# Phases of four column tiles, with each chunk's PSUM sum over two blocks, in a two-layer graph kernel

## Chip, cores and metric

One Trainium2 chip, the same program on its 8 cores, each with its own inputs. The metric is the device time in microseconds of the slowest core, the median of several runs. The cores don't exchange data: core c computes rows 512 c to 512 c + 511 of the result, and for that the whole first layer.

## What is computed

x is 4096 x 256 and adj 4096 x 4096, float32. Cut to its core, the reference is

```python
def layer0(x, adj, w):
    dinv = (sum(adj, axis=1) + 1.0) ** -0.5
    aug = dinv[:, None] * (adj + eye) * dinv[None, :]
    return relu(aug @ x @ w)
x = layernorm(x + layer0(x, adj, w0))
x = layernorm(x + layer1(x, adj, ...))   # attention over adj, adj @ (x @ W), gates
```

Layer 0 needs the degree of each of the 4096 nodes (a row sum of adj) before that node's row of x @ w may be used, and the sum over all nodes.

## The kernel before

Nodes stand in 32 tiles of 128, adj's rows (the outputs of layer 0) in 8 chunks of 512 columns of the transposed matrix. Layer 0 is `agg[chunk] += sta[tile].T @ block[tile, chunk]`, with `sta` the tile's rows of x @ w scaled by dinv. Every operand is split in a high and a low float32r part, and three matmuls (high x high, high x low, low x high) replace one: ScalarE writes `part_hi` (`high`, L858), VectorE `part_lo` (`low`, L591), and likewise `sta_hi` (L865) and `sta_lo` (L631).

The tiles are taken in phases (`PHASES`, L40). A phase runs its tiles over all 8 chunks; each chunk's sum over the phase's tiles grows in two PSUM banks (two halves of 256 output columns), `bank_l` and `bank_a` in turn, and `keep` (L605; L603 in phase 0) adds it into `agg` in SBUF on VectorE. So each chunk costs two additions of 128x512 a phase. Before, phases of two tiles run up to tile 16, phases of four tiles from 16 to 24, and one of eight at the end (24 to 32), which is interleaved with layer 1's work. `groups` (L71) cuts a phase into units ("blocks" of adj): up to four tiles of one chunk. `plan` (L118) lists the units; a "Y" unit computes x @ w for some tiles of the next phase (`y_batch`, L505), and `EARLY_Y` (L84) tells how many phases get theirs before phase 0.

Degrees. A node tile's row sum has two parts. Columns from the start of its own phase on are read as plain rows of adj in pieces of 1024 columns (`row_pieces` L76; `load_row` on SyncE, L371; `row_sum` with an accumulating activation on ScalarE, L843). Columns to the left of that are already in SBUF as blocks of earlier phases: GpSimd adds the block's tiles into `deg_left` (`left_sum`, L980, with a drain behind each add, L982 and L984), and TensorE closes them with a matmul against ones (`left_degrees`, L501). A unit whose chunk is still to come is "summed". GpSimd also adds the identity to the diagonal squares of adj (L967) before ScalarE may convert that block, and takes the power -1/2 (`roots`, L989).

The end of a phase. The next phase's `sta` needs its degrees. `AHEAD` = 3 units before the end VectorE runs `degrees` (L620, L624) behind that unit's `low` and the `keep` of the unit two before; GpSimd runs `roots` one unit later in its own order; ScalarE writes `sta_hi` behind its last `high` of the phase; VectorE writes `sta_lo` behind its last `low`, then the `keep` of the unit two before the last, then the next phase's first `low`. TensorE waits for `sta_ready` at the phase's start, and for the bank's `keep` at the first unit of a chunk (L468).

Queues are in order and written out by hand. SyncE issues all loads in the order of `phase_steps` (L202): a unit's block, then its share of the next phase's row pieces, all of which are placed before the last 3 units. There are buffers for 6 two-tile blocks in `raw` (RAW), 6 two-tile parts (PARTS) and 4 row pieces. A block load waits (L388, L390) for `low` and, if summed, for GpSimd's sum of the block that had the buffer; a row piece waits for `row_sum` of four pieces before. ScalarE takes `high` and `row_sum` in the same order. `XT_LOADS` (L86) places loads of x transposed for the Y units in a phase, at its third unit, behind the wait for `rows_ready` (L377) if they reach the last four tiles of `nodes`. `SETUP` (L87) names the phase with the set-up of layer 1's scores: constants are loaded at the end of the phase before, VectorE builds `a_rep` (L716) after it, TensorE multiplies (`score_setup`, L537, which makes `rows_ready`) before the last unit of phase SETUP, and VectorE copies the result after that phase (L721, L724).

Of the kernel before, what the change touches and what calls it, by code (L numbers as in the profile page):

```python
# [30 lines left out]
P = 128  # L31
TILES = N // P
CHUNK = 512
CHUNKS = N // CHUNK
RT = CHUNK // P
# [1 line left out]
EPS = 1e-5  # L37
SLOPE = 0.01

PHASES = [(0, 2), (2, 4), (4, 6), (6, 8), (8, 10), (10, 12), (12, 14), (14, 16), (16, 20), (20, 24), (24, 32)]  # L40
LAST = len(PHASES) - 1
FIRST_SUMMED = 1
LAG = 3
# [5 lines left out]
def phase_of(tile):  # L49
    return next(k for k, (a, b) in enumerate(PHASES) if a <= tile < b)  # L50


def chunks_of(k):

    a, b = PHASES[k]
    return range(a // RT, (b - 1) // RT + 1)
# [13 lines left out]

def groups(k):  # L71
    a, b = PHASES[k]
    return [(t, min(t + RT, b)) for t in range(a, b, RT)]


def row_pieces(k):  # L76

    a, b = PHASES[k]
    first = a * P if a >= FIRST_SUMMED * RT else 0
# [1 line left out]

EARLY_Y = 4  # L84

XT_LOADS = [(0, 2, -2), (2, 8, -1), (8, 12, 3), (12, 16, 5), (16, 20, 6), (20, 24, 8), (24, 32, 9)]  # L86
SETUP = 6  # L87

X_LOADS = [(0, 8, 0), (8, 24, 3), (24, 32, 6)]

# [27 lines left out]
def plan():  # L118

    units = [Unit("Y", b=b) for k in range(EARLY_Y) for b in batches_of(k)]  # L120
    for k in range(LAST):
        of_phase = [Unit("L", k, i, g) for i in chunk_order(k) for g in range(len(groups(k)))]
        for m, b in enumerate(batches_of(k + 1) if k + 1 >= EARLY_Y else []):
            of_phase.insert(4 + 2 * m, Unit("Y", b=b))
        units += of_phase


# [99 lines left out]
def two_layers(nc, x, xt, rows, blocks, own, w0, w_sa, w_sat, a_cols, w_gc, b_gc, w_sum, w_self, b_ab, eye, out):  # L227
    with ExitStack() as ctx:
# [9 lines left out]
        nodes = sb("nodes", [P, TILES, D])  # L238
# [8 lines left out]
        deg_left = sb("deg_left", [P, CHUNKS - FIRST_SUMMED, CHUNK])  # L247
# [47 lines left out]
        bank_e = [psum("bank_e0"), psum("bank_e1")]  # L295
        bank_t = [psum("bank_t0"), psum("bank_t1")]
# [8 lines left out]
        y_kept = sem("y_kept")  # L305
# [30 lines left out]
        def raw_block(u):  # L336
            return raw[:, u.place * 2 * CHUNK:u.place * 2 * CHUNK + u.width]
# [13 lines left out]
        def banks_of(u):  # L351
            if u.kind == "L":
                return {"l": bank_l, "a": bank_a, "e": bank_e}[u.bank]
            if u.kind == "Y" and u.n < START[0]:
                return [(bank_e + bank_t)[u.n]]
            return bank_a if u.kind == "A" else bank_e

        def sta_slot(u, t):
# [229 lines left out]
        def _(dve):  # L588
# [106 lines left out]
                low(u)  # L695
            for u in UNITS[:START[0]]:
                dve.wait_ge(unit_used, u.n + 1)
                dve.tensor_copy(nodes[:, u.tiles[0]:u.tiles[1], :].rearrange("p t d -> p (t d)"),
                                banks_of(u)[0][:, 0:u.width]).then_inc(y_kept, 1)
            degrees(0)  # L700
            low(UNITS[START[0]])
            stationary_low(0)
            for k in range(LAST):
# [9 lines left out]
                if k == SETUP - 1:  # L713
                    dve.wait_ge(consts_in, 16 * len(consts))
                    for s in range(2 * H):
                        ins = dve.tensor_scalar(a_rep[:, s, :], ones[:], a_sb[:, s:s + 1], None, ALU.mult)  # L716
# [112 lines left out]
            for g in range(2):  # L829
                dve.wait_ge(root_done, CHUNKS + g + 1)  # L830
                for r in range(2 * g, 2 * g + 2):
                    ins = normalise(val[:, r, :], r)
# [128 lines left out]
        def _(pool):  # L961
# [7 lines left out]

            def left_sum(u):  # L970
                raw_loaded(pool, u)
                first = max(0, PHASES[u.k][1] - RT * u.i) * P
                to = deg_left[:, u.i - FIRST_SUMMED, first:]
                tile = [raw_block(u)[:, t * CHUNK + first:(t + 1) * CHUNK] for t in range(u.count)]
                if u.k == 0:
                    terms = [(tile[0], tile[1])] + [(to, b) for b in tile[2:]]
                else:
                    terms = [(to, b) for b in tile]
                for n, (p, q) in enumerate(terms):
                    ins = pool.tensor_tensor(to, p, q, ALU.add)  # L980
                    if n < len(terms) - 1:
                        pool.drain()  # L982
                ins.then_inc(sums_done, 1)
                pool.drain()  # L984
# [104 lines left out]
```

## Time and profile before

| | |
|---|---|
| median of 3 runs | 577.86 us (577.2 to 578.46) |
| the profiled execution's own time | 576.86 us |
| its span on the slowest core (core 7) | 575.0 us (the 8 cores: 570.7 to 575.0) |
| TensorE matmul busy | 502.9 us, 87% (ends modelled, so an upper value) |
| VectorE busy | 450.5 us, 78% |
| ScalarE busy | 329.0 us, 57% |
| GpSimd busy | 282.8 us, 49% |
| moved by DMA | 124.64 MB, mean 217 GB/s |
| mean granted TensorE clock on core 7 | 0.969 |

All rows are of core 7, the slowest, and of one profiled execution; times in them are microseconds from the span's start. PE is TensorE, PEld its weight loads, DVE VectorE, ACT ScalarE, POOL GpSimd, SP SyncE; a q behind a name is that engine's sequencer. A busy share is a mean over stages with different limits, so the stages are looked at one by one. Phases begin, on TensorE, at 29.0, 66.5, 94.3, 123.7, 151.7, 177.2, 203.2, 229.3, 260.9, 308.3 and 360.1 us.

### The profile page before, as it was taken

Reading aid. Unit: us, or ns where it says so; the run is one execution under the profiler, and the core shown is the slowest. Engines: PE = TensorE matmul, PEld = TensorE weight load, DVE = VectorE, ACT = ScalarE, POOL = GpSimd, SP = SyncE. Lnnn points to the kernel's source line nnn. Section 1 sums busy time; section 2 is a strip of 40 time slices with the busy share of each in tenths; the row PEclk is TensorE's granted clock in tenths of the full one; section 3 lists DMA queues with packets and bytes.
Section 4 is the critical chain, followed back from the end, with each engine's and each line's share of the span. In section 5 each row is a group of like instructions: output and inputs, shape, how many; then the busy total and the mean of one; then the engine's idle time right before and its main releaser. Section 6 shows DMA issues by size and latency. Waiting matters only on the chain.

```text
span 575.0 us, 6695 instructions; the slowest of 8 cores (570.7 to 575.0 us)
## 1 busy us (share of the span) xinstructions
PE 502.9 (87%) x2282; PEld 412.6 (72%) x2282; DVE 450.5 (78%) x627; ACT 329.0 (57%) x443; POOL 282.8 (49%) x214
## 2 busy tenths in 40 slices
PE   5169787889898989979999999999899998989894
PEld 4147665667687877858888888888688777867683
DVE  3136979797889999898676577569999998898835
ACT  4655756564846749464564366256777394856601
POOL 0114989899999978295253410035340725417001
PEclk9778999999999999999999999999999999999798
DMA  8999996999899999977699487974253372320000
GB/s 217 244 299 334 278 308 174 324 311 318 228 332 261 299 310 271 326 236 253 221 248 338 104 304 258 319 268 156 74 220 134 123 246 79 141 74 1 0 2 36
DMA packets 30530, 124.64 MB, mean 217 GB/s; under 512 B 4000, under 2 KB 5536, under 8 KB 24864
## 3 DMA queue, kind: packets, MB, share of 16 engines
q1 hardware_dynamic: 30496, 124.21, 68.3%
q8 instruction: 18, 0.29, 0.2%
q14 instruction: 16, 0.13, 0.1%
HBM read 123.67 MB, written 0.52 MB: 216 GB/s over the span
## 4 chain that ended last, share of the span: by engine, by line
PE 30%; POOLq 22%; issue 19%; DVE 10%; POOL 9%; DMA 5%; ACT 4%; DVEq 1%; SPq 0%; ACTq 0%
PE bank_a L489 13%; PE bank_l L489 13%; POOLq L984 11%; POOLq L982 9%; POOL deg_left L997 5%; DVE part_lo L591 4%; DMA pieces<-in_rows 4%; DVE agg L605 2%; DVE sta_lo L631 2%; PE bank_e L517 2%; DMA raw<-in_blocks 1%; POOL dinv L989 1%; ACT part_hi L858 1%; PE bank_e L489 1%; ACT pieces L900 1%
## 5 line engine op out<-in xcount | busy, mean ns | idle before, releaser
L591 DVE TENSOR_TENSOR part_lo<-raw,part_hi 128x1024 fp32r<-128x1024 f32 (+1 forms) x104 | 184.4, 1773 | 55.3 <-ACT part_hi L858 54.7
L858 ACT ACTIVATE part_hi<-raw 128x1024 fp32r<-128x1024 f32 (+1 forms) x104 | 143.6, 1387 | 113.5 <-POOL raw L967 31.1
L980 POOL TENSOR_TENSOR deg_left<-deg_left,raw 128x512 f32<-128x512 f32 (+1 forms) x100 | 176.9, 1769 | 20.7 <-DMA raw<-in_blocks 7.0
L489 PE MATMUL bank_l<-part_hi,sta_hi 128*128 128x512 f32 x288 | 116.2, 404 | 26.2 <-ACT sta_hi L865 12.5
L489 PE MATMUL bank_a<-part_hi,sta_hi 128*128 128x512 f32 x272 | 108.3, 398 | 26.6 <-DVE agg L605 17.1
L489 PE MATMUL bank_l<-part_hi,sta_lo 128*128 128x512 f32 x288 | 114.0, 397 | 0.0
L489 PE MATMUL bank_l<-part_lo,sta_hi 128*128 128x512 f32 x288 | 114.0, 396 | 0.0
L489 PE MATMUL bank_a<-part_lo,sta_hi 128*128 128x512 f32 x272 | 106.6, 392 | 0.0
L489 PE MATMUL bank_a<-part_hi,sta_lo 128*128 128x512 f32 x272 | 106.5, 392 | 0.0
L843 ACT ACTIVATE pieces<-pieces 128x1024 f32<-128x1024 f32 (+3 forms) x80 | 77.7, 971 | 32.3 <-DMA pieces<-in_rows 31.6
L997 POOL TENSOR_TENSOR deg_left<-deg_left,nodes 128x256 f32<-128x256 f32 x32 | 35.8, 1149 | 101.5 <-ACT deg_left L882 101.5
L489 PEld LDWEIGHTS bank_l<-part_hi,sta_hi 128*128 128x128 f32 x288 | 55.0, 191 | 40.8 <-DVE part_lo L591 13.0
L489 PEld LDWEIGHTS bank_a<-part_hi,sta_hi 128*128 128x128 f32 x272 | 51.6, 190 | 42.9 <-issue 25.7
L489 PEld LDWEIGHTS bank_l<-part_hi,sta_lo 128*128 128x128 f32 x288 | 55.1, 191 | 12.2 <-DVE sta_lo L631 0.3
L489 PEld LDWEIGHTS bank_l<-part_lo,sta_hi 128*128 128x128 f32 x288 | 55.1, 192 | 11.4 <-DVE part_lo L591 0.6
L605 DVE TENSOR_TENSOR agg<-bank_l,agg 128x512 f32<-128x512 f32 x84 | 54.4, 682 | 9.2 <-PE bank_l L489 8.0
L489 PEld LDWEIGHTS bank_a<-part_hi,sta_lo 128*128 128x128 f32 x272 | 51.5, 189 | 11.0
L489 PEld LDWEIGHTS bank_a<-part_lo,sta_hi 128*128 128x128 f32 x272 | 51.6, 190 | 10.3
L605 DVE TENSOR_TENSOR agg<-bank_a,agg 128x512 f32<-128x512 f32 x74 | 47.9, 680 | 3.2 <-PE bank_a L489 3.2
L989 POOL TENSOR_TENSOR dinv<-degp,half 128x2 f32<-128x2 f32 (+2 forms) x11 | 14.8, 1344 | 70.7 <-DVE degp L624 43.9
L489 PE MATMUL bank_e<-part_hi,sta_hi 128*128 128x512 f32 x80 | 33.0, 413 | 4.1 <-DVE part_lo L591 4.1
L631 DVE SCALAR_TENSOR_TENSOR sta_lo<-nodes,dinv,sta_hi 128x256 fp32r<-128x256 f32 x32 | 31.3, 1031 | 4.0 <-ACT sta_hi L865 4.0
(114 smaller groups left out, 598.3 us busy)
## 6 DMA issues: line engine op xcount, KB each, us to landing
pieces<-in_rows SPq DMA_DIRECT2D x66, 512.0 KB, 9.8
raw<-in_blocks SPq DMA_DIRECT2D x64, 512.0 KB, 9.7
raw<-in_blocks SPq DMA_DIRECT2D x32, 1024.0 KB, 7.2
raw<-in_own SPq DMA_DIRECT2D x8, 1024.0 KB, 5.1
pieces<-in_rows SPq DMA_DIRECT2D x8, 256.0 KB, 8.9
nodes<-in_xt SPq DMA_DIRECT2D x4, 512.0 KB, 8.7
nodes<-in_x SPq DMA_DIRECT2D x2, 1024.0 KB, 9.0
nodes<-in_x SPq DMA_DIRECT2D x1, 2048.0 KB, 15.5
```

Source lines behind the costliest of these rows:

```text
L489: ins = pe.matmul(banks[h][:], sta[:, s, h * P:(h + 1) * P], mov[:, cols], start=first and n == 0, stop=last and n == len(order) - 1)
L517: ins = pe.matmul(banks_of(u)[j // 2][:, (j % 2) * D:(j % 2 + 1) * D], sta[:, at], mov[:, h, :], start=h == 0 and m == 0, stop=h == H - 1 ...
L591: dve.tensor_tensor(part(part_lo, u), source(u), part(part_hi, u).bitcast(F32), ALU.subtract).then_inc(lo_ready, 1)
L605: dve.tensor_tensor(agg[:, u.i, h, :], banks[h][:], agg[:, u.i, h, :], ALU.add).then_inc(kept[h], 1)
L631: ins = dve.scalar_tensor_tensor(out=sta_lo[:, t % STA, :], in0=nodes[:, t, :], scalar=dinv[:, t:t + 1], in1=sta_hi[:, t % STA, :].bitcast ...
L843: act.activation(piece, piece, ACT.Copy, accum_out=deg_parts[:, st, w:w + 1]).then_inc(row_done, 1)
L858: act.activation(part(part_hi, u), source(u), ACT.Copy).then_inc(hi_ready, 1)
L980: ins = pool.tensor_tensor(to, p, q, ALU.add)
L982: pool.drain()
L984: pool.drain()
L989: pool.tensor_tensor(dinv[:, a:b], degp1[:, a:b], half[:, 0:b - a], ALU.pow).then_inc(dinv_ready, 1)
L997: pool.tensor_tensor(val[:, r, :], val[:, r, :], nodes[:, RT * c + r, :], ALU.add).then_inc(added, 1)
```

## The change

The phases between tile 4 and tile 16 become four tiles wide, as those from 16 to 24 are. Non-last phases are cut into units of two tiles throughout, so a chunk has one unit in phases 0 and 1 and two units (g = 0 and 1) in the others, which accumulate in the same banks before one `keep`. For tiles 16 to 24 this halves the blocks that were four tiles wide. The last phase keeps blocks of four tiles. There are then 8 phases: (0,2), (2,4), five of four tiles and (24,32); called phases 0 to 7, of which 2 to 6 have four tiles. Y batches for tiles 4 to 24 cover four tiles each, 12 batches become 8, the places of XT_LOADS, EARLY_Y and SETUP follow the new numbering, and the half-width sums of `left_sum` in chunks 1 to 3 go, since a phase now begins where a chunk begins. RAW, PARTS, PIECES and AHEAD are as they were.

```diff
-PHASES = [(0, 2), (2, 4), (4, 6), (6, 8), (8, 10), (10, 12), (12, 14), (14, 16), (16, 20), (20, 24), (24, 32)]
+PHASES = [(0, 2), (2, 4), (4, 8), (8, 12), (12, 16), (16, 20), (20, 24), (24, 32)]
 def groups(k):
     a, b = PHASES[k]
-    return [(t, min(t + RT, b)) for t in range(a, b, RT)]
+    step = RT if k == LAST else 2
+    return [(t, t + step) for t in range(a, b, step)]
-EARLY_Y = 4
-
-XT_LOADS = [(0, 2, -2), (2, 8, -1), (8, 12, 3), (12, 16, 5), (16, 20, 6), (20, 24, 8), (24, 32, 9)]
-SETUP = 6
+EARLY_Y = 3
+
+XT_LOADS = [(0, 2, -2), (2, 8, -1), (8, 12, 2), (12, 16, 3), (16, 20, 4), (20, 24, 5), (24, 32, 6)]
+SETUP = 5
         for m, b in enumerate(batches_of(k + 1) if k + 1 >= EARLY_Y else []):
-            of_phase.insert(4 + 2 * m, Unit("Y", b=b))
+            of_phase.insert(8 + 4 * m, Unit("Y", b=b))
             if u.kind == "Y" and u.n < START[0]:
-                return [(bank_e + bank_t)[u.n]]
+                return [bank_e[0:1], bank_e[1:2], bank_t][u.n]
                 dve.wait_ge(unit_used, u.n + 1)
-                dve.tensor_copy(nodes[:, u.tiles[0]:u.tiles[1], :].rearrange("p t d -> p (t d)"),
-                                banks_of(u)[0][:, 0:u.width]).then_inc(y_kept, 1)
+                t0, t1 = u.tiles
+                for j in range(0, t1 - t0, 2):
+                    ins = dve.tensor_copy(nodes[:, t0 + j:t0 + j + 2, :].rearrange("p t d -> p (t d)"), banks_of(u)[j // 2][:])
+                ins.then_inc(y_kept, 1)
             def left_sum(u):
                 raw_loaded(pool, u)
-                first = max(0, PHASES[u.k][1] - RT * u.i) * P
-                to = deg_left[:, u.i - FIRST_SUMMED, first:]
-                tile = [raw_block(u)[:, t * CHUNK + first:(t + 1) * CHUNK] for t in range(u.count)]
+                to = deg_left[:, u.i - FIRST_SUMMED, :]
+                tile = [raw_block(u)[:, t * CHUNK:(t + 1) * CHUNK] for t in range(u.count)]
```

## Rows read from the trace of the kernel before

**Rows 1.** The chain of waits from 59 to 170 us: start, us, what
```profile
by line: POOLq L984 45.9%; POOLq L982 38.3%; issue 8.6%; POOL dinv L989 3.5%; POOLq L1020 2.6%; POOL raw L967 1.6%; POOL deg_left L980 1.1%
...
100.74 0.13 issue
```

**Rows 2.** Timeline of TensorE: start, us, what; in brackets the idle time before
```profile
66.51 0.39 PE L489 MATMUL bank_l<-part_hi,sta_hi 128*128 128x512 f32 x1
66.74 0.39 PE L489 MATMUL bank_l<-part_lo,sta_hi 128*128 128x512 f32 x1
...
91.15 0.47 PE L489 MATMUL bank_a<-part_hi,sta_hi 128*128 128x512 f32 x1 [2.56 <-DVE agg L605]
```

**Rows 3.** Busy time by phase: stretch, length, PE, PEld, DVE, ACT, POOL, clock, DMA, GB/s
```profile
29.00:66.50 37.50, 28.23 (x96) 20.85 (x97) 24.07 (x29) 24.43 (x36) 17.08 (x13) 0.83 0.99 309
66.50:94.30 27.80, 23.23 (x101) 18.13 (x100) 23.24 (x28) 13.90 (x22) 24.58 (x18) 1.00 0.82 248
94.30:151.70 57.40, 47.85 (x213) 38.10 (x214) 48.89 (x59) 35.27 (x53) 51.53 (x34) 1.00 0.94 292
151.70:203.20 51.50, 47.78 (x226) 39.53 (x224) 48.30 (x62) 32.46 (x52) 47.70 (x30) 1.00 0.98 292
203.20:260.90 57.70, 53.17 (x248) 44.33 (x249) 53.88 (x65) 34.59 (x53) 39.72 (x25) 0.97 0.88 275
260.90:308.30 47.40, 47.40 (x226) 39.83 (x225) 36.83 (x33) 25.99 (x31) 17.73 (x13) 1.00 0.84 258
308.30:360.10 51.80, 51.39 (x258) 43.63 (x257) 32.52 (x36) 27.55 (x32) 14.54 (x9) 1.00 0.69 246
```

**Rows 4.** SyncE's own waits: us in total, times, longest
```profile
SPq L390 <- POOL deg_left L980: 77.6, 23, 14.1
```

**Rows 5.** Groups by form: busy us, mean ns of one, idle before
```profile
L980 POOL TENSOR_TENSOR deg_left<-deg_left,raw 128x512 f32<-128x512 f32 x94 | 171.7, 1827 | 19.8 <-DMA raw<-in_blocks 7.0 <-issue 5.4
L605 DVE TENSOR_TENSOR agg<-bank_l,agg 128x512 f32<-128x512 f32 x84 | 54.4, 682 | 9.2 <-PE bank_l L489 8.0
L631 DVE SCALAR_TENSOR_TENSOR sta_lo<-nodes,dinv,sta_hi 128x256 fp32r<-128x256 f32 x32 | 31.3, 1031 | 4.0 <-ACT sta_hi L865 4.0
L865 ACT ACTIVATE sta_hi<-nodes,dinv 128x256 fp32r<-128x256 f32 x32 | 13.9, 499 | 10.6 <-POOL dinv L989 10.6
```

**Rows 6.** Timelines of SyncE and ScalarE in phase 1
```profile
61.03 0.33 SPq L371 DMA_DIRECT2D pieces<-in_rows  x1
...
79.59 1.06 ACT L858 ACTIVATE part_hi<-raw 128x1024 fp32r<-128x1024 f32 x1 [1.24 <-DMA raw<-in_blocks]
```

**Rows 7.** Timelines of VectorE and TensorE at the end at 260.9 us
```profile
242.62 0.17 DVE L620 TENSOR_REDUCE degp<-deg_parts 128x4 f32<-128x20 f32 x1
...
249.99 5.78 DVE L631 SCALAR_TENSOR_TENSOR sta_lo<-nodes,dinv,sta_hi 128x256 fp32r<-128x256 f32 x4
...
256.89 2.28 DVE L591 TENSOR_TENSOR part_lo<-raw,part_hi 128x2048 fp32r<-128x2048 f32 x1
...
256.52 0.77 PE L489 MATMUL bank_a<-part_hi,sta_hi 128*128 128x512 f32 x1 [4.12 <-DVE agg L605]
257.08 0.63 PE L489 MATMUL bank_a<-part_lo,sta_hi 128*128 128x512 f32 x1
257.51 0.63 PE L489 MATMUL bank_a<-part_hi,sta_lo 128*128 128x512 f32 x1
```

**Rows 8.** Timeline of VectorE at the end at 203.2 us
```profile
198.28 3.04 DVE L716 TENSOR_SCALAR nodes<-ones,a_sb 128x128 f32<-128x128 f32 x4
```

**Rows 9.** DMA issues: count, KB each, median us to landing
```profile
nodes<-in_xt SPq DMA_DIRECT2D x1, 1024.0 KB, 16.0
```

**Rows 10.** Timeline of VectorE at the end at 360.1 us
```profile
342.10 0.18 DVE L620 TENSOR_REDUCE degp<-deg_parts 128x8 f32<-128x40 f32 x1
...
350.05 3.25 DVE L631 SCALAR_TENSOR_TENSOR sta_lo<-nodes,dinv,sta_hi 128x256 fp32r<-128x256 f32 x8 [0.89 <-ACT sta_hi L865]
...
354.42 2.28 DVE L591 TENSOR_TENSOR part_lo<-raw,part_hi 128x2048 fp32r<-128x2048 f32 x1
```

## The prediction

> **What bounds the kernel now.** I read the chain of waits first, then busy time by phase, then the timelines around a phase's end, because the change moves those ends. Phase boundaries were taken from the timeline of TensorE, at the first matmul of each phase. From 59 to 170 us the chain is wholly GpSimd: column-sum adds (L980, shown through the drains L982 and L984 that close them) and almost nothing else [rows 1]. Phase 1 and the phases of tiles 4 to 12 are thus not TensorE's: matmuls start every 0.227 us [rows 2], so a block of two tiles (12 matmuls) costs 2.72 us, and a phase of four tiles with its Y batch of 24 matmuls (3.0 us, and 0.7 us before the next block) has 16 x 2.72 + 3.7 = 47.2 us of TensorE work. Phase (16,20) takes just that, 47.4 us. Tiles 4 to 8 take 57.4, 8 to 12 51.5, 12 to 16 57.7 [rows 3]: 25 us over the floor. SyncE in turn waits for those adds 77.6 us in all before it may reload a block's buffer [rows 4], and the DMA engines are 94 and 98% busy at 292 GB/s from 94 to 203 us [rows 3]. So GpSimd and DMA set the first third together, TensorE the rest up to 360 us, with stalls at phase ends.
>
> **What the change removes.** Per pair of phases joined (three pairs), 16 of 32 PSUM-to-agg additions go: 48 x 0.68 = 33 us of VectorE [rows 5]. VectorE is busy 48.9 of 57.4 us and 53.9 of 57.7 us there, which looks like a bound but is no link of the chain before 170 us [rows 1, 3]. Directly I count it at nothing: it is gained through waits that end on L605. The wait that counts is the last block of a phase: it needs the bank of two chunks before, whose L605 stands behind sta_lo (L631) in VectorE's queue; TensorE stood 2.56 us for it before 91.15 us [rows 2], and the ends of phases 1 to 4 and 7 each show such a wait. With two blocks per chunk, the last block (g=1) takes no new bank, so this stall goes at the ends of phases 2 to 6 of the new list; it stays at those of 0 and 1, which don't change.
>
> Here a rule bears on the sum. GpSimd's adds last 1.83 us in the mean [rows 5]. The Trainium skill (SBUF — State Buffer, Who interferes with whom) says that a VectorE instruction with two SBUF inputs contends with GpSimd's reads, and one with a single SBUF input does not. L605 reads a PSUM bank and agg: by this rule the 48 removed additions give GpSimd nothing, and the L591 subtractions (two SBUF inputs), whose number per tile is unchanged, go on slowing it. Without the rule, 16 fewer in tiles 4 to 8 could save GpSimd up to 16 x 0.68 = 11 us there.
>
> **Phase 1, tiles 2 and 3 (was 27.8 us).** It must now bring in the row sums of four tiles, not two: 16 pieces instead of 8, 3.67 MB more (2 x 3584 columns x 512 bytes), at 309 GB/s, the rate of the stretch with 99% DMA share [rows 3], 11.9 us. They are not spread but all come in its first five steps, 3 or 4 a block, and ScalarE's and SyncE's queues are in order, so the next block's part_hi stands behind them. In before, the first row piece that needs a freed buffer is issued at 61.03 us and the block after all rows is converted at 79.59 us [rows 6]. Followed piece by piece at 1.75 us each (0.524 MB at 300 GB/s), with four piece buffers, that conversion comes at some 89 us: +9. The phase's chain then has two more sta_hi and sta_lo tiles, 2 x 0.5 and 2 x 1.03 us [rows 5]: +3. Sum +12. Bounds: +5, if the 18% of DMA share left idle in that phase takes up 5 us of the bytes, and +18, if four pieces in flight don't fill the engines.
>
> **Phase 2, tiles 4 to 8 (57.4).** Blocks of 8.4 MB, rows of 6.3, xt 0.5: 15.2 MB, 52 us at the 292 GB/s of that stretch. GpSimd: 24 full adds; 12 blocks x 3.9 us (two adds of 1.83 us [rows 5] with a pause of 0.13 us behind each [rows 1]) and some 5 us of diagonal and root: 52. TensorE 47.2. The three end together at 52 to 56; I take 54: -3.4.
>
> **Phase 3, tiles 8 to 12 (51.5).** 14.1 MB (47 us), ten summed blocks (44 us), TensorE 47.2 plus the stall below: 50, -1.5.
>
> **The new stall at a phase's end.** AHEAD stays 3 units, which are now 3 x 2.72 us. degrees() runs on VectorE behind the L605 of the block five from the end, that is 4 x 2.72 - 1.4 = 9.4 us before the phase ends. The chain after it for four tiles, from the end at 260.9: L620 at 242.62, four L631 5.78 us, the next block's L591 at 256.89 [rows 7], 14.3 us, less some 2.5 us lost there to a late sum and late part_hi; so 12 against 9.4: 2.6 us of stall at the ends of phases 2 to 5. Bounds: 0 (L631 at the 0.41 us each of the last end [rows 10]) and 5.
>
> **Phase 4, tiles 12 to 16 (57.7).** 47.2 + 2.6; a_rep (L716, 3.04 us on VectorE between phases [rows 8]) moves with SETUP to this end and now adds to a wait that is already due: +3.0; a gap of 4.12 us was followed by matmuls at 0.43 us instead of 0.227, and cost 1.7 us [rows 7]: +1.7. Sum 54.5: -3.2 (-7 to 0). **Phase 5, tiles 16 to 20 (47.4).** Its blocks are halved and the kernel before has no stall here. 47.2 + 1.9 (the score matmuls) + 2.6 + 1.3 (score_rows on VectorE): 53.0, +5.6 (+2 to +8). **Phase 6, tiles 20 to 24 (51.8).** TensorE has 43.5 + 6.3 = 49.8. SyncE's load of xt for tiles 24 to 32 now waits for rows_ready, made near the end of phase 5, and holds every block and row piece behind it. That transfer of 1 MB took up to 16 us to land in before [rows 9]; the wait ends some 6 us before phase 6, and the block is needed 5 us into it: 0.5 us (0 to 6). Its end has eight tiles: L620 at 342.10, next L591 at 354.42 and 2.3 us long [rows 10]: 14.6 us and 0.7 to the first matmul, against a lead that was three blocks of 5.4 us and is now 9.4: stall 6.0. Sum 49.8 + 0.5 + 6.0 = 56.3: +4.5 (0 to +8).
>
> Phase 0 and the last phase run as before: 0. Y batches, diagonal and roots keep their number or are joined: within 0.5 us. Six half-width adds fewer on GpSimd (5 us) are in phases 2 to 4 above. Sum: +12 - 3.4 - 1.5 - 3.2 + 5.6 + 4.5 = +14.0. On the span of 575.0 us, with 576.86 us as the profiled run's own time, that is 590.9; the median of the runs lies 1.0 above the profiled run: 591.9.
>
> **Rivals.**
> A, faster. The chain at a phase's end fits into 9.4 us, because VectorE, with 16 additions less a phase, reaches it early and L631 finds GpSimd idle (0.41 us a tile, as at 350 us). For: VectorE's share falls by a fifth. Against: degrees() waits for TensorE's own block, not for VectorE's backlog, and GpSimd has started the next phase's sums at each end but the last. It decides where the chain for four tiles takes less than 9.4 us. Then phase 2 is 52, 3 47.5, 4 50.2, 5 49.1, 6 50.3 and phase 1 +8 of bytes: +8 - 5.4 - 4 - 7.5 + 1.7 - 1.5 = -8.7: 569.
> B, hardly any change: stalls come as forecast but phase 1 pays only what its idle DMA share doesn't cover (+5), and the SETUP stall overlaps the other: +14 - 7 - 4 = +3, about 581.
> C, worse: in phase 2 the run of 12 summed blocks outruns the six block buffers, so TensorE waits for loads that wait for adds, in phase 3's start too: 58 and 53, and phase 1 +18: +14 + 4 + 3 + 6 = +27, 605.
>
> **Chances.** Forecast with its bounds (583 to 599) 0.57, A 0.18, B 0.15, C 0.10. The range leaves out most of A and the far part of C: 577 to 604. A difference of 0.2%, some 1.2 us, is about what a measurement of this kernel can tell from none. Faster 0.20 (A and the low end of B), the same 0.06, slower 0.74.
>
> **What the profile after would show.** Phase 1 of 38 to 43 us with ScalarE waiting on row pieces; phase 2 at 52 to 56 us with DMA share near 1 and GpSimd in the chain; no L605 wait of TensorE ahead of a phase's last block from phase 2 on, but one at the first block of phases 3 to 7, behind L631 and L591, of 2 to 3 us and 5 to 6 us into phases 5 and 7; L605 with some 112 instead of 160 additions; L980's mean still near 1.8 us. I am wrong if phase 1 grows by less than 7 us, or if phases begin without a wait; the first would be the DMA's room, the second an AHEAD that suffices.

## The result and the profile after

The changed kernel takes 602.2 us (median of 4 runs, 600.63 to 603.54); the kernel before, measured beside it, 578.16 us (4 runs, 577.2 to 578.7). The ratio is 1.0417 with a 95% interval of 1.0385 to 1.0449: slower by 24.0 us, where 591.9 us, 14.0 us slower, was forecast. The profiled execution took 603.54 us; its slowest core is now core 6.

The head of its page, then core 1 and core 6 of the view by core (span, mean granted TensorE clock):

```profile
span 601.6 us, 6635 instructions; the slowest of 8 cores (586.1 to 601.6 us)
...
PE 516.6 (86%) x2282; PEld 421.8 (70%) x2282; DVE 434.9 (72%) x586; ACT 331.6 (55%) x456; POOL 262.2 (44%) x205
```

```profile
core 1: 586.1 us, clock 0.957
...
core 6: 601.6 us, clock 0.944
```

The cores lie 15.5 us apart; before it was 4.3 (570.7 to 575.0). So part of the loss is spread: the mean over the cores went from 572.7 to 593.7 us, +21.0, the slowest one from 575.0 to 601.6, +26.6. The stages below are means of the 8 cores for that reason, each from the first matmul of a phase to that of the next, one profiled execution per kernel (the forecasts are differences worked out on core 7; a gap at the start of a phase counts to the phase before):

| stage | before | after | difference | forecast |
|---|---|---|---|---|
| start and tiles 0-2 | 67.4 | 67.7 | +0.3 | 0 |
| 2-4 (phase 1) | 26.7 | 42.2 | **+15.5** | +12 |
| 4-8 (phase 2) | 56.3 | 55.4 | -0.9 | -3.4 |
| 8-12 (phase 3) | 51.5 | 50.5 | -1.0 | -1.5 |
| 12-16 (phase 4) | 57.9 | 53.2 | -4.7 | -3.2 |
| 16-20 (phase 5) | 47.4 | 50.9 | +3.5 | +5.6 |
| 20-24 (phase 6) | 51.4 | 59.1 | **+7.7** | +4.5 |
| 24-32 (last phase) to the end | 214.1 | 214.8 | +0.7 | 0 |

Busy time by phase on core 6, phases 1 to 6, in the columns of [rows 3]:

```profile
70.10:114.00 43.90, 30.34 (x106) 23.04 (x105) 26.24 (x31) 26.19 (x42) 27.96 (x19) 0.81 0.96 297
114.00:168.70 54.70, 48.13 (x226) 39.76 (x224) 42.32 (x38) 31.84 (x48) 45.63 (x30) 1.00 0.81 266
168.70:218.30 49.60, 49.30 (x225) 40.90 (x225) 40.59 (x40) 30.53 (x46) 37.52 (x24) 0.97 0.87 274
218.30:274.60 56.30, 49.49 (x224) 40.86 (x225) 42.76 (x44) 32.35 (x46) 37.46 (x26) 0.97 0.79 251
274.60:325.50 50.90, 50.88 (x233) 42.61 (x234) 38.42 (x43) 20.72 (x31) 17.00 (x13) 0.97 0.52 178
325.50:387.20 61.70, 53.77 (x258) 44.31 (x256) 36.50 (x45) 33.07 (x43) 11.03 (x9) 0.97 0.75 253
```

Against [rows 3], phase 1 turned from a stage with room (DMA share 0.82) into one of transfers: share 0.96 at 297 GB/s, and the granted clock fell from 1.00 to 0.81 (in the mean of the cores from 0.97 to 0.83) as TensorE stood still between blocks. In phases 2 to 4 VectorE's load went down by 6.6 to 11.1 us a phase (core 7 before, core 6 after), and the DMA share too, to 0.81, 0.87 and 0.79, but the phases became only 0.9 to 4.7 us shorter in the mean. Phase 6 takes 61.7 us with TensorE busy 53.8.

The additions of `keep` are now L606. There are 112, as forecast, instead of 160. TensorE's waits for them, all within phase 1 (us, times, longest):

```profile
PE bank_a L490 <- DVE agg L606: 9.9, 3, 5.5
PE bank_l L490 <- DVE agg L606: 3.6, 2, 2.5
```

From phase 2 on no matmul waits for a `keep`, where the kernel before lost 17.9 us in 12 such waits from tile 4 to tile 16. What took their place is in TensorE's timeline, at the last block of phase 1 and at the first blocks of phases 3 and 5:

```profile
108.70 0.77 PE L490 MATMUL bank_a<-part_hi,sta_hi 128*128 128x512 f32 x1 [5.49 <-DVE agg L606]
...
168.70 0.62 PE L490 MATMUL bank_l<-part_hi,sta_hi 128*128 128x512 f32 x1 [4.84 <-DVE part_lo L592]
...
274.62 0.71 PE L490 MATMUL bank_l<-part_hi,sta_hi 128*128 128x512 f32 x1 [4.03 <-issue]
```

The wait before 168.70 is the forecast one; VectorE's timeline shows its chain:

```profile
156.43 0.16 DVE L621 TENSOR_REDUCE degp<-deg_parts 128x4 f32<-128x20 f32 x1
...
160.62 5.64 DVE L632 SCALAR_TENSOR_TENSOR sta_lo<-nodes,dinv,sta_hi 128x256 fp32r<-128x256 f32 x4 [1.52 <-ACT sta_hi L868]
166.19 1.27 DVE L606 TENSOR_TENSOR agg<-bank_l,agg 128x512 f32<-128x512 f32 x2
167.39 2.34 DVE L592 TENSOR_TENSOR part_lo<-raw,part_hi 128x1024 fp32r<-128x1024 f32 x2
```

From L621 to the first matmul it takes 12.3 us. Over the phases this gap came out uneven: 5.0 us on all cores at the start of phase 3, 0 to 1.5 at phase 4, 4.2 at phase 5, none at phase 6, 2.3 at phase 7. (Gaps in the text are counted from start to start of two matmuls, less 0.227 us; the brackets in the lines show up to 0.2 us less.)

In phase 1 the `keep` that TensorE waits for is late because VectorE, whose queue it stands in, waits for ScalarE, and ScalarE for row pieces. Who waited for whom from 70 to 114 us (us, times, longest):

```profile
DVE part_lo L592 <- ACT part_hi L861: 16.7, 5, 5.1
...
ACT pieces L846 <- DMA pieces<-in_rows: 12.1, 9, 2.9
```

The pieces stand in ScalarE's queue ahead of the blocks' conversions (timeline of ScalarE):

```profile
78.36 1.06 ACT L846 ACTIVATE pieces<-pieces 128x1024 f32<-128x1024 f32 x1 [2.89 <-DMA pieces<-in_rows]
...
86.74 1.06 ACT L846 ACTIVATE pieces<-pieces 128x1024 f32<-128x1024 f32 x1 [2.88 <-DMA pieces<-in_rows]
...
91.74 1.06 ACT L846 ACTIVATE pieces<-pieces 128x1024 f32<-128x1024 f32 x1 [0.79 <-DMA pieces<-in_rows]
...
94.20 1.06 ACT L861 ACTIVATE part_hi<-raw 128x1024 fp32r<-128x1024 f32 x1 [0.69 <-DMA raw<-in_blocks]
```

The block behind all 16 pieces, the sixth of the phase, is converted at 94.20 us, 24.1 us after the phase's start; in the kernel before it was 13.1 us after it [rows 6]. In the mean of the cores it is 22.9 against 10.6 us. What this does to TensorE in phase 1, in the mean of the cores: its waits of over 0.2 us grow from 3.0 to 12.6 us (of which those ahead of the last block from 2.7 to 4.9), and 24 of its 96 matmuls instead of 4 start some 0.43 us apart and not 0.227, at the lower of the two clock levels (1.2 instead of 2.4 GHz), which is another 4.2 us. So of the 15.5 us some 9.6 are waits and 4.2 the clock behind them.

Phase 6: SyncE's own waits (us, times, longest), then its timeline and ScalarE's:

```profile
SPq L379 <- PE bank_t L543: 15.4, 1, 15.4
```

```profile
307.04 0.43 SPq L372 DMA_DIRECT2D pieces<-in_rows  x1
...
322.92 0.33 SPq L379 DMA_DIRECT2D nodes<-in_xt  x1
...
332.05 1.06 ACT L861 ACTIVATE part_hi<-raw 128x1024 fp32r<-128x1024 f32 x1 [11.22 <-DMA raw<-in_blocks]
```

SyncE issues nothing for 15.4 us, until 2.6 us before the phase begins; the block loaded behind that reaches ScalarE at 332.05, 6.5 us into a phase that uses a block in 2.7 us. TensorE then has gaps of 3.41 us before 334.50 and 2.35 before 342.58, and next to them matmuls that start 0.42 instead of 0.227 us apart (timeline of TensorE):

```profile
334.50 0.50 PE L490 MATMUL bank_a<-part_hi,sta_hi 128*128 128x512 f32 x1 [3.41 <-DVE part_lo L592]
...
342.58 0.51 PE L490 MATMUL bank_l<-part_hi,sta_hi 128*128 128x512 f32 x1 [2.35 <-DVE part_lo L592]
...
343.75 0.63 PE L490 MATMUL bank_l<-part_hi,sta_hi 128*128 128x512 f32 x1
344.17 0.63 PE L490 MATMUL bank_l<-part_lo,sta_hi 128*128 128x512 f32 x1
```

### The profile page after: what moved, and what is told of

Same layout as the page of the kernel before. It is cut to its first block, busy times and chain, and to the rows that moved or that the text cites. A ratio compares the mean times of both kernels' runs of the same rounds, so it can differ in the third digit from the quotient of the medians.

```text
span 601.6 us, 6635 instructions; the slowest of 8 cores (586.1 to 601.6 us)
## 1 busy us (share of the span) xinstructions
PE 516.6 (86%) x2282; PEld 421.8 (70%) x2282; DVE 434.9 (72%) x586; ACT 331.6 (55%) x456; POOL 262.2 (44%) x205
## 4 chain that ended last, share of the span: by engine, by line
PE 30%; POOLq 24%; issue 22%; POOL 8%; DMA 6%; DVE 5%; ACT 3%; SPq 1%; DVEq 1%; ACTq 0%
PE bank_l L490 14%; PE bank_a L490 13%; POOLq L986 12%; POOLq L984 10%; POOL deg_left L999 4%; DMA pieces<-in_rows 4%; DMA raw<-in_blocks 2%; DVE part_lo L592 2%; PE bank_e L518 1%; DVE agg L606 1%; POOLq L1022 1%; PE bank_e L490 1%; ACT pieces L903 1%; POOL rstd L1013 1%; POOL deg_left L1005 1%
## 5 line engine op out<-in xcount | busy, mean ns | idle before, releaser
L592 DVE TENSOR_TENSOR part_lo<-raw,part_hi 128x1024 fp32r<-128x1024 f32 (+1 forms) x120 | 195.2, 1647 | 81.7 <-ACT part_hi L861 81.0
L982 POOL TENSOR_TENSOR deg_left<-deg_left,raw 128x512 f32<-128x512 f32 x94 | 157.3, 1673 | 42.8 <-DMA raw<-in_blocks 30.1
L490 PE MATMUL bank_l<-part_hi,sta_hi 128*128 128x512 f32 x288 | 121.0, 421 | 42.1 <-DVE part_lo L592 14.5
L490 PE MATMUL bank_l<-part_lo,sta_hi 128*128 128x512 f32 x288 | 118.5, 412 | 0.0
L490 PE MATMUL bank_l<-part_hi,sta_lo 128*128 128x512 f32 x288 | 117.9, 410 | 0.0
L846 ACT ACTIVATE pieces<-pieces 128x1024 f32<-128x1024 f32 (+1 forms) x80 | 79.1, 989 | 36.9 <-DMA pieces<-in_rows 36.2
L999 POOL TENSOR_TENSOR deg_left<-deg_left,nodes 128x256 f32<-128x256 f32 x32 | 34.5, 1108 | 101.1 <-ACT deg_left L885 101.1
L490 PEld LDWEIGHTS bank_l<-part_hi,sta_lo 128*128 128x128 f32 x288 | 57.8, 201 | 13.3 <-DVE sta_lo L632 0.3
L991 POOL TENSOR_TENSOR dinv<-degp,half 128x4 f32<-128x4 f32 (+2 forms) x8 | 12.7, 1591 | 110.6 <-DVE degp L625 83.1
L490 PEld LDWEIGHTS bank_a<-part_lo,sta_hi 128*128 128x128 f32 x272 | 53.0, 195 | 10.7
L606 DVE TENSOR_TENSOR agg<-bank_l,agg 128x512 f32<-128x512 f32 x60 | 39.1, 682 | 13.4 <-PE bank_l L490 12.9
L606 DVE TENSOR_TENSOR agg<-bank_a,agg 128x512 f32<-128x512 f32 x50 | 32.9, 682 | 9.2 <-PE bank_a L490 9.2
```

The source lines that it names most:

```text
L490: ins = pe.matmul(banks[h][:], sta[:, s, h * P:(h + 1) * P], mov[:, cols], start=first and n == 0, stop=last and n == len(order) - 1)
L592: dve.tensor_tensor(part(part_lo, u), source(u), part(part_hi, u).bitcast(F32), ALU.subtract).then_inc(lo_ready, 1)
L606: dve.tensor_tensor(agg[:, u.i, h, :], banks[h][:], agg[:, u.i, h, :], ALU.add).then_inc(kept[h], 1)
L846: act.activation(piece, piece, ACT.Copy, accum_out=deg_parts[:, st, w:w + 1]).then_inc(row_done, 1)
L991: pool.tensor_tensor(dinv[:, a:b], degp1[:, a:b], half[:, 0:b - a], ALU.pow).then_inc(dinv_ready, 1)
L999: pool.tensor_tensor(val[:, r, :], val[:, r, :], nodes[:, RT * c + r, :], ALU.add).then_inc(added, 1)
```

## The experiments

Twelve kernels were run, e1 to e12; the expectations call some of them by these names. Stage times are again means over 8 cores. The kernel before took 577.97, 578.79 and 580.07 us on the three chips used, and each total is to be read against the one given with it. Where a kernel was run once, a difference under some 2 us in its total says nothing.

### Phase 1: bytes, pieces or the chain at its end

**e1: row pieces of tiles 6 and 7 left out** (their degrees are then too small).

```diff
-    return [(st, w, c, min(c + PIECE, N)) for st in range(a, b) for w, c in enumerate(range(first, N, PIECE))]
+    return [(st, w, c, min(c + PIECE, N)) for st in range(a, min(b, a + 2) if k == 2 else b) for w, c in enumerate(range(first, N, PIECE))]
```

> The changed kernel without the row pieces of tiles 6 and 7: 8 pieces in phase 1 as before the change, none of these two tiles' row sums from their own columns on (their degrees are then too small). If phase 1 (tiles 2 and 3, mean of the cores 26.7 us before and 42.2 after) grew because it has to bring in the rows of four tiles, it falls to 28 to 31 us, the 3 us of two more stationary tiles being left, and the time to some 590 us. If the longer chain at the phase's end or the two-block chunks are the cause, phase 1 stays above 38 us and the time within 4 us of 602.

Measured 589.07 us (578.79 before, beside it). Phase 1 took 31.0 us instead of 42.2; all other stages stayed within 0.9 us. So the row sums brought forward cost 11.2 of the 15.5 us. The other 4.3 fit the longer chain at the phase's end (four `sta_hi` and `sta_lo` instead of two): in this run the gap before the last block is 5.4 us in the mean of the cores, against 2.7 in the kernel before (2.56 in [rows 2]), and the slow matmuls behind it cost 1.3 us more than there. No run shortened that chain alone, so this part is read from the trace and not tested.

**e2: the same pieces, but 64 of 1024 columns each**: all their waits and turns in the queues, a sixteenth of the bytes.

```diff
-    return [(st, w, c, min(c + PIECE, N)) for st in range(a, b) for w, c in enumerate(range(first, N, PIECE))]
+    return [(st, w, c, min(c + (64 if k == 2 and st >= a + 2 else PIECE), N)) for st in range(a, b) for w, c in enumerate(range(first, N, PIECE))]
```

> The changed kernel with the row pieces of tiles 6 and 7 cut to 64 of 1024 columns each: the same number of pieces at the same places of all queues, with 1/16 of their bytes (the degrees of these tiles are then too small). If it is the 3.7 MB that cost phase 1 its time, it takes 29 to 33 us, within 2 us of the kernel without these pieces. If it is their number and order (ScalarE and SyncE take them one by one ahead of the next block, four buffers, some 9 us to landing each), it stays at 37 to 42 us.

593.55 us (578.79 before), phase 1 34.5 us, between the two expectations. Of the 11.2 us, 7.7 go with the bytes and 3.5 remain with thin pieces, so those are number and order. Busy time by phase, phase 1 of core 6:

```profile
68.90:103.20 34.30, 26.61 (x106) 20.73 (x105) 25.61 (x31) 19.31 (x40) 28.08 (x19) 0.90 0.88 259
```

The DMA share is 0.88 instead of 0.96 and the clock 0.90 instead of 0.81.

### Phases 2 to 4: what paces them

In the changed kernel the chain of waits from 114 to 170 us, which is phase 2, is again GpSimd's (core 6):

```profile
by line: POOLq L986 40.6%; POOLq L984 40.5%; issue 15.0%; POOL deg_left L982 2.5%; POOL raw L970 1.7%; POOLq L1022 1.5%
```

**e5: GpSimd adds one of a block's two tiles from phase 2 on** (half of the left column sums is left out).

```diff
-                    terms = [(to, b) for b in tile]
+                    terms = [(to, b) for b in (tile[:1] if u.k >= 2 else tile)]
```

> The changed kernel in which GpSimd adds one of the two tiles of each summed block from phase 2 on (12, 10, 8, 6 and 4 adds instead of 24, 20, 16, 12 and 8; the degrees are then too small). If GpSimd's run of summed blocks paces phase 2 and makes its diagonal blocks and its last chain late (gaps of some 2 us before the two diagonal blocks, 5.0 us at the start of phase 3), phase 2 falls from 55.4 to 48 to 51 us and phase 4 from 53.2 to about 51.5. If DMA paces phase 2 (15.2 MB, 52 us at 292 GB/s), it stays at 53 us or more.

584.48 us (577.97 before, beside it): 17.7 less than the changed kernel. Phases 2, 3 and 4 took 47.4, 47.5 and 48.4 us; the floor worked out for TensorE was 47.2. Core 0, phases 2 and 3:

```profile
111.50:158.80 47.30, 47.30 (x225) 39.75 (x224) 35.52 (x39) 31.55 (x47) 21.46 (x18) 1.00 0.91 292
158.80:206.20 47.40, 47.40 (x225) 39.82 (x225) 34.59 (x39) 31.35 (x46) 19.77 (x15) 1.00 0.92 308
```

In the mean of the cores phases 2 and 3 move 28.7 MB here in 94.9 us, 302 GB/s, where the forecast put 29.3 MB at 292 GB/s, 100 us. So DMA does not hold phase 2 at 52 us; GpSimd's sums do, at 55.4. Of the 8.0 us won there, 5.0 are the gap at the start of phase 3, which is gone. VectorE's timeline shows one half of the reason (core 0):

```profile
152.00 2.57 DVE L632 SCALAR_TENSOR_TENSOR sta_lo<-nodes,dinv,sta_hi 128x256 fp32r<-128x256 f32 x4 [1.51 <-ACT sta_hi L868]
```

Four `sta_lo` take 2.57 us there (3.6 on four of the eight cores) and 5.64 us in the changed kernel. The other half is that VectorE starts the degree reduction L621 9.6 to 11.0 us before the phase's end and not 7.3, as it no longer waits for the blocks late behind GpSimd. GpSimd's sums thus cost twice, in their own time and in the end chain.

**e6: each `keep` of phases 2 to 4 made twice** (the first into `score_rows`, which is not yet in use, with a drain behind it).

```diff
+                        if 2 <= u.k <= 4:
+                            dve.tensor_tensor(score_rows[:].rearrange("p s d -> p (s d)"), banks[h][:], agg[:, u.i, h, :], ALU.add)
+                            dve.drain()
```

> The changed kernel with each L606 addition of phases 2 to 4 made twice (the first into a buffer that nobody reads yet, with a drain behind it), that is with as many additions there as before the change. If the additions taken away were hidden and only their place in the queue counts, phases 2 to 4 (55.4, 50.5 and 53.2 us) grow by no more than 1.5 us each, where the longer keep delays the chain at the end, and GpSimd's adds keep their mean of 1.7 us. If VectorE's busy time bounded these phases, each grows by 16 x 0.68 = 11 us or most of it.

615.81 us, +13.6 on the changed kernel; phases 2, 3 and 4 by +3.3, +6.9 and +4.8, which is more than 1.5 and less than 11 us each, so neither expectation was met. Timeline of VectorE on core 4, one addition of 0.68 us and its copy, and GpSimd's adds by form:

```profile
130.07 0.68 DVE L607 TENSOR_TENSOR score_rows<-bank_l,agg 128x512 f32<-128x512 f32 x1
130.82 0.69 DVE L609 TENSOR_TENSOR agg<-bank_l,agg 128x512 f32<-128x512 f32 x1
```

```profile
L985 POOL TENSOR_TENSOR deg_left<-deg_left,raw 128x512 f32<-128x512 f32 x94 | 155.0, 1649 | 39.1 <-DMA raw<-in_blocks 26.0 <-issue 6.5
```

48 extra additions (33 us busy) cost 15 us in these phases, though by the chain of waits VectorE is no bound there; how much of this the drains make was not tried. Most of it comes through the end chain: the gaps at the starts of phases 3 to 5 grow from 5.0, 1.0 and 4.2 us in the mean to 6.6, 5.2 and 7.2, which is 8.8 of the 15 us. GpSimd's add stays at 1649 ns in the mean (1673 in the changed kernel).

### The end of a phase

**e7: in the kernel before, the `keep` put ahead of `sta_lo`.**

```diff
-                    if u.n == START[k + 1] - 1:
-                        stationary_low(k + 1)
                     keep_upto(u.n - 2)
+                    if u.n == START[k + 1] - 1:
+                        stationary_low(k + 1)
```

> The kernel before, with the keep of the unit two before placed ahead of sta_lo at each phase's end. TensorE's wait before the last block of each phase (2.7 us at several ends, 4.1 at 256 us) goes. If those waits are paid only where GpSimd and DMA don't pace (after 170 us), tiles 4 to 12 stay within 1.5 us of 56.3 and 51.5 us, tiles 12 to 16 fall from 57.9 by 2 to 5 us, and the time is 573 to 576 us. If they were paid at each end, the time falls by 12 us or more, to 566. If the later sta_lo moves the wait to the next phase's first block, no change.

582.83 us (581.74 to 583.57; 577.97 before), ratio 1.0088 [1.0072, 1.0103]: slower by 0.9%, which none of the three expectations had. The last block no longer waits, and the next phase's first one does instead (timeline of TensorE, core 6):

```profile
93.38 0.47 PE L489 MATMUL bank_l<-part_hi,sta_hi 128*128 128x512 f32 x1 [2.38 <-DVE agg L605]
```

The gap of 2.56 us [rows 2] has become one of 2.38 at the first block, and one of 5.0 us appeared at the start of (16,20), where there was none. So taking away the last block's stall gives nothing by itself while the chain behind it (`sta_lo`, `low`) stays as long: it is one chain, and the bank was only the first to ask for it.

**e9: in the changed kernel, degrees and roots five blocks ahead in phases 2 to 6** (the last row piece and the degree matmuls move likewise).

```diff
+def ahead(k):
+    return 5 if 2 <= k < LAST else AHEAD
...
-                    if u.n == START[k + 1] - AHEAD:
+                    if u.n == START[k + 1] - ahead(k):
                         degrees(k + 1)
...
-                    if u.n == START[k + 1] - AHEAD + 1:
+                    if u.n == START[k + 1] - ahead(k) + 1:
                         roots(k + 1)
```

> The changed kernel with the next phase's degrees, roots and last row piece 5 units ahead of a phase's end instead of 3, in phases 2 to 6. If the gaps at the first block of phases 3 and 5 (5.0 and 4.2 us) and 7 (2.3) come from too short a lead of the chain degrees, root, sta_hi, sta_lo, they go or fall below 1.5 us each, and the time falls by 6 to 10 us from 602. If they come from GpSimd, which reaches the roots and the diagonal blocks late behind its run of sums, the gap of phase 3 stays at 4 us or more and the others shrink by at most the 1 us that VectorE's queue gives: within 4 us of 602.

599.78 us (580.07 before on that chip). In the mean of the cores the gap at phase 3 fell from 5.0 to 2.1 us (0 to 4.4 by core), that at phase 5 from 4.2 to 1.6, and that at phase 7 from 2.3 to 0.5. But GpSimd began `dinv` only 5.9 us after the reduction (147.7 to 153.6 us in phase 2 of core 7), since it came to it behind its sums, and new gaps, one of 2.8 us in phase 2 of that core, stand inside the phases. Phases 2 to 6 (54.5, 49.8, 51.4, 50.1 and 57.4) are together 5.9 us below those of the changed kernel, of some 12 us of gaps: a longer lead alone brings about half where GpSimd is behind.

### Phases 5 and 6

**e3: blocks of four tiles again from tile 16.**

```diff
-    step = RT if k == LAST else 2
+    step = RT if a >= 16 else 2
...
-            of_phase.insert(8 + 4 * m, Unit("Y", b=b))
+            of_phase.insert((4 + 2 * m) * len(groups(k)), Unit("Y", b=b))
```

> The changed kernel with tiles 16 to 24 in blocks of four tiles again, as before the change, and the Y batches at the places that go with them. If halving these blocks costs the time in phases 5 and 6 (a shorter lead for the chain at a phase's end, and less work for TensorE ahead of the block that SyncE holds), phase 5 returns from 50.9 to 49 (47.4 and the 1.9 of the score matmuls) and phase 6 from 59.1 to 52 to 54 us: time some 594 us. If SyncE's wait for rows_ready costs by itself, phase 6 stays above 57 us.

589.71 us (578.79 before). Phase 6 went from 59.1 to 51.7 us, what it was before; phase 5 stayed at 51.3. SyncE's hold is still there (its own waits, core 4):

```profile
SPq L379 <- PE bank_t L543: 12.8, 1, 12.8
```

The gap at the start of the last phase (2.3 us) is gone, as three blocks of four tiles are a lead long enough; that at the start of phase 5 is 5.2 us. So of the 7.4 us won, 2.3 are the end stall, and the other 5.1 were the hold, which costs nothing where each block covers 5.4 us of TensorE instead of 2.7.

**e4: the set-up of scores one phase earlier.**

```diff
-SETUP = 5
+SETUP = 4
```

> The changed kernel with SETUP 4 instead of 5, so that rows_ready is there a whole phase before the load of x transposed that waits for it. If this wait, 15.4 us of SyncE's, costs phase 6 (51.4 before, 59.1 after in the mean of the cores), it falls to 53 to 55 us, and the 4.2 us gap at the start of phase 5 shrinks to about 1 while one of 4 us comes to the start of phase 4: time 596 to 598 us. If phase 6 is slow because its blocks are halved, it stays at 57 to 61 us and the time within 2 us of 602.

594.0 us (578.79 before). Phase 6 53.6, phase 5 48.6, phase 4 52.0; phase 3 53.5 (+3.0, as `a_rep` now ends that phase). SyncE no longer waits at L379 at all, and the 2.3 us at the start of the last phase remain. Phase 6 won 5.5 us, about what the hold cost by the run above (5.1). The hold and the short cover are thus one loss, and taking either away is enough. The last phase took 217.0 us here, 2.2 more than in the changed kernel; why, no run tells.

### A better version

**e10: in the kernel before, the set-up only moved to the middle of its phase** (behind the fourth unit), so that `a_rep` and `score_rows` leave the phases' ends.

```diff
-                if k == SETUP - 1:
+                    if k == SETUP and u.n == START[k] + 3:
...
-                if k == SETUP:
+                    if k == SETUP + 1 and u.n == START[k] + 3:
```

> The kernel before, with a_rep and score_rows built behind the fourth unit of phases 6 and 7 and not between phases, and the keep left where it was. If this is what made e8 6 us faster than e7, and moving the keep cost 5 us as in e7, the time is 572 to 574 us. If its gain is only the 2.2 and 0.6 us gaps of before at 203 and 229 us, it is 575 to 576 us.

576.68 us (575.8 to 577.27) against 580.07, ratio 0.9938 [0.9915, 0.9961]: 3.4 us faster than the kernel before on that chip, the best of the twelve and more than the 2.8 us of the two gaps. Tiles 10 to 12 take 23.8 us instead of 26.1, and 14 to 16 30.5 instead of 31.6. **e8: with the keep ahead of `sta_lo` as well** ("the last" in its expectation is e7):

> As the last, and with a_rep and score_rows built by VectorE behind the fourth unit of phases 6 and 7 and not between phases. The 2.2 us gap at 203 us and the 0.6 us gap at 229 us go too: 1 to 3 us less than without this, 571 to 574 us. If the wait at 203 us had another cause, the same time as the last kernel.

576.81 us (10 runs) against 577.97 on another chip, ratio 0.9985 [0.9976, 0.9995], so not the 571 to 574 us expected. The ratios are taken against the kernel before on each chip; by them the keep's place takes away some 2.7 us of the gain here, and cost 4.9 us alone.

**e11: the merge only where it gains, tiles 12 to 16, on top of the moved set-up.**

```diff
-PHASES = [(0, 2), (2, 4), (4, 6), (6, 8), (8, 10), (10, 12), (12, 14), (14, 16), (16, 20), (20, 24), (24, 32)]
+PHASES = [(0, 2), (2, 4), (4, 6), (6, 8), (8, 10), (10, 12), (12, 16), (16, 20), (20, 24), (24, 32)]
...
-    return [(t, min(t + RT, b)) for t in range(a, b, RT)]
+    step = 2 if a == 12 else RT
+    return [(t, min(t + step, b)) for t in range(a, b, step)]
```

> e10 with only tiles 12 to 16 made one phase with two blocks a chunk; tiles 0 to 12 as before, 16 to 24 in blocks of four. The change then stands where GpSimd has 16 full adds in 47 us. If the cost of the changed kernel is the rows brought forward into phases 1 and 2 and GpSimd's runs there, tiles 12 to 16 fall from 57.9 to 49 to 52 us, the phase before (26.1) grows by 3 to 8 us for twice the row pieces, and the time is 568 to 575 us. If the rows brought forward cost there what they did in phase 1 (15 us), it is 580 us or more.

580.31 us (10 runs) against 580.07, ratio 1.0001 [0.9986, 1.0016], which is 3.6 us more than e10. (XT_LOADS and the places of the Y units follow the new list.) Tiles 12 to 16 gain 6.3 us (56.6 to 50.3), and 10 to 12 lose 11.1 (23.8 to 34.9). Busy time by phase on core 7, tiles 10 to 12, first with the moved set-up alone:

```profile
179.60:203.60 24.00, 24.00 (x114) 19.86 (x114) 23.31 (x30) 13.49 (x22) 20.75 (x15) 1.00 0.98 291
```

and then with this merge:

```profile
179.60:216.30 36.70, 29.85 (x129) 23.74 (x128) 28.21 (x32) 23.73 (x39) 23.37 (x16) 0.91 0.99 305
```

That phase had its DMA share at 0.98 already: the rows of two more tiles (2 x 2560 columns x 512 bytes, 2.62 MB, 8.6 us at 305 GB/s) are paid in full, with a longer end chain on top. It is phase 1 of the changed kernel once more, in another place: the loss belongs to the step from two tiles to four. The kernel before has this step too, ahead of tile 16: its phase (14,16) takes 31.6 us where (12,14) takes 26.3, some 5 us more. A merge further forward so moves the step to where a node's row is read over more columns, 2560 from tile 12 and 3584 from tile 4 instead of 2048 from tile 16; that this is why it costs more there is inferred from the three places and was not tested.

**e12: the changed kernel mended**, with blocks of four tiles from tile 16 and the moved set-up.

```diff
-    step = RT if k == LAST else 2
+    step = RT if a >= 16 else 2
...
-                if k == SETUP - 1:
+                    if k == SETUP and u.n == START[k] + 3:
```

> The changed kernel with blocks of four tiles from tile 16 on (as e3) and a_rep and score_rows behind the fourth unit of phases 5 and 6. Phase 6 stays at 52 us, the gap of 4.2 to 5.2 us at the start of phase 5 falls to 1 to 2: 584 to 588 us. What is left above the kernel before is then phase 1. If the gap stays, GpSimd's late root or sta_lo makes it and not a_rep: 589 us, as e3.

588.49 us (580.07 before), against the 584 to 588 expected; the gap at the start of phase 5 is 2.2 us. Phases 2 to 6 take 55.8, 50.8, 50.5, 49.6 and 51.7 us, 10.7 less than in the changed kernel. Tiles 4 to 24 are 258.4 us, against 264.5 in the kernel before and 262.3 in the one with the moved set-up alone: the wide phases do win 3.9 us of their own. Phase 1, 42.7 against 26.7, takes back 16.0.

## Why the prediction came out as it did

The sign was right, and so was the largest term, phase 1; the size was 10 us short. The 602.2 us lie inside the stated range (577 to 604) but 3 us above the forecast's own bounds (583 to 599): the range reached so far only by taking in part of rival C, whose costs in phases 2 and 3 did not come. That is luck. The order of the other terms was not right either, as phase 6 came out above phase 5. By its steps:

- **Phase 1, +12.** Measured +15.5. The mechanism holds: leaving the pieces out gives 11.2 back, and the rest fits the end chain. The conversion "at some 89 us" was forecast 22.5 us after the phase's start, 9 later than before; it came 24.1 us after it on core 6, and 12.3 later than before in the mean of the cores. What the sum had no term for is the clock. TensorE's waits grew by 9.6 us (on core 6 the third to sixth block waited 1.3, 4.4, 3.5 and 0.7 us, the last 5.7), less than the 12 forecast, and the slow matmuls behind them added 4.2. The prediction had read just that cost, 1.7 us, in [rows 7] and put it into phase 4 alone.
- **Phase 2, -3.4, with "DMA 52 us".** Measured -0.9. Two steps failed. One is the DMA term: with half the sums, phases 2 and 3 moved their loads at 302 GB/s in 47.4 and 47.5 us. DMA had room and GpSimd had none. The DMA share of 0.94 and 0.98 in [rows 3] was read as a bound, where it was the rate at which buffers came free. The other is that the sum took the longest of three loads, 54 us, and left out the stall at this phase's own end, which is 5.0 of the 55.4 us.
- **Phase 3, -1.5** measured -1.0: 1.0 us of gap at its end where 2.6 were forecast, but 1.9 us of slow matmuls behind the gap at its start, which had no term.
- **"Directly I count it at nothing."** The 48 additions removed were not free: adding 48 back, with drains, cost 15 us, of which 8.8 through the gaps at the phases' starts. The sum missed little by it, since GpSimd's pace hides the gain in phase 2; that it shows in phase 4 (-4.7) is likely and was not tested by itself.
- **The contention rule.** L606 reads one PSUM bank and one SBUF tile. In tiles 4 to 8 and 8 to 12 GpSimd's full add took 1.80 and 1.80 us before, 1.70 and 1.75 with half of these additions, and 1.71 and 1.60 with as many as before again (e6), so it does not grow with their number; the 0.10 us less would be 2.4 us over 24 adds. The Trainium skill (SBUF — State Buffer, Who interferes with whom) says that a VectorE instruction with at most one SBUF input does not contend with GpSimd, and the trace agrees; the sum of 11 us "without the rule" was rightly left out. It also says that one with two SBUF inputs contends with a GpSimd instruction that reads SBUF, and the runs agree: `sta_lo` took 1.41 us a tile beside the sums, and 0.64 to 0.9 at the end of phase 2 with half of them.
- **The stall at a phase's end, 2.6 us.** It came behind L631 and L591, as forecast, but uneven: 5.0, 0 to 1.5, 4.2 (forecast 5.6 with `a_rep`), none (forecast 3.9 with `score_rows`) and 2.3 us (forecast 6.0) at the starts of phases 3 to 7. The prediction had named phases that begin without a wait as a sign of being wrong, and phase 6 is one. The chain length was right (12.3 us against 12 at phase 3). The lead of 9.4 us was wrong: from L621 to the phase's end without the gap it is 11.0 us at phases 4, 5 and 7 (10.8 to 11.0) and 12.8 at phase 6, where the score matmuls run in it, but 7.3 at phase 3, as VectorE reaches L621 late there. Phase 6's chain of 12.5 us just fits.
- **The last block's stall goes.** It did, from phase 2 on. But the keep put first in the kernel before shows that this is worth nothing by itself: the chain behind it, `sta_lo` and `low`, is late next.
- **Phase 4, -3.2** measured -4.7, within its bounds: the gap of 4.2 us at its end where 5.6 were forecast, and the slow matmuls behind it (1.7 us forecast, 1.8 measured) fall into phase 5. **Phase 5, +5.6** measured +3.5: 47.2 and 1.9 us as forecast, those 1.8, and no stall at its end. The halved blocks cost nothing there (51.3 us with blocks of four tiles, 50.9 without).
- **Phase 6, +4.5.** Measured +7.7, with the terms exchanged: the step "the wait ends some 6 us before phase 6" failed, as it ended 2.6 us before it, and its 0.5 us was some 5.3, while the end stall of 6.0 was 2.3. I took the block as "needed 5 us into it"; it reached ScalarE 6.5 us into it, and its followers were late as well.
- **One core for all.** The terms added up for one core; the chip's time is the slowest core's, and the changed kernel's cores lie 15.5 us apart. The mean over cores gives +21.0. Phase 4 ranges from 51.7 to 56.4 us over the cores and phase 6 from 56.4 to 61.7; why some cores are late there stays open.

Rival A (569) needed phases that begin without a wait, and got one of five (phase 6). B (581) needed room in phase 1's DMA share, and that room was used up at 0.96. C (605) names the nearest number, for partly the wrong place: its phase 1 (+18) nearly came, its overrun of the buffers in phases 2 and 3 (58 and 53) did not.

## To carry over

Before phases are joined, add up which work of the whole next phase becomes due in the one before. In this kernel the step from two tiles to four cost 16 us at tile 2 and 11 at tile 10, against some 5 ahead of tile 16, where the kernel before has it, and the 3.9 us that the wide phases win do not pay for moving it forward. Where waits are added on TensorE, add the slower matmuls behind them. A busy share near 1 is no proof of a bound, as a buffer that comes free late can pace an engine to look full: halve the suspected work of one of the two and see whether the stage moves. Cover is counted in time and not in buffers; halving a block halves what each wait may last.

## What the runs showed of the hardware

- Four `sta_lo` on VectorE (128x256, scalar_tensor_tensor) take longer the more of GpSimd's adds run beside them: 1.66 us with none (e9), and 2.57, 3.6, 4.65 and 5.65 us with 1.1, some 2.5, 3.8 and 5.1 us of adds beside (changed kernel and e5, by core and phase), which is 0.8 us more for each us of adds. I had expected the sums to cost GpSimd's own time and not to be the main term of VectorE's end chain.
- GpSimd's add of 128x512 falls from 2.30 to 1.68 us in the mean of tiles 20 to 24, and from 1.87 to 1.46 in 16 to 20, when VectorE's `low` runs in pieces of two tiles instead of four. Where blocks of four tiles were put back from tile 16 (e3), it was 1.76 to 1.90 again in 16 to 20 and 1.76 or 2.30, by core, in 20 to 24. So the width of the blocks does it; that the longer `low` of VectorE is what slows the sums is argued, not shown.
- With all 8 cores loading, the DMA engines carried 291 to 309 GB/s a core in stages with a share of 0.98 or 0.99, and up to 308 at a share of 0.92; so at these rates the share alone does not tell how much room is left.
